# Zero multiplications on TensorE at two waits of a fused decoder layer

**Trace summary.** One profiled execution on the slowest core, in us unless ns is written; L12 is line 12 of the kernel. 1 busy time (PEld: TensorE's weight loads), 2 busy tenths in 40 slices (PEclk: granted clock), 3 DMA queues, 4 the chain that ended last, 5 costly groups with the idle time before them and its releaser, 6 DMA issues.

```text
span 1165.3 us, 30716 instructions
## 1 busy us (share of the span) xinstructions
PE 1100.4 (94%) x11415; PEld 558.4 (48%) x11415; DVE 575.0 (49%) x1821; ACT 893.0 (77%) x1369; POOL 131.5 (11%) x215
## 2 busy tenths in 40 slices
PE   7879999947999999999999999999999995999997
PEld 3547766633334444444444444444444442777775
DVE  7999999987221221312213113122131122788886
ACT  4657665747888989989899899899998994556654
POOL 1253566632000000000000000000000000000000
PEclk9999999979999999999999999999999997999999
DMA  4578999950321312212213122122131200000000
GB/s 159 181 273 320 415 397 395 371 232 1 89 81 57 111 57 74 93 56 85 82 56 112 56 81 86 56 94 73 59 109 56 81 31 2 1 15 7 7 15 15
DMA packets 32319, 132.23 MB, mean 113 GB/s; under 512 B 4384, under 2 KB 11532, under 8 KB 32140
## 3 DMA queue, kind: packets, MB, share of 16 engines
q1 hardware_dynamic: 32268, 131.62, 31.3%
HBM read 78.00 MB, written 53.61 MB: 113 GB/s over the span
## 4 chain that ended last, share of the span: by engine, by line
PE 74%; POOL 10%; issue 8%; DVE 6%; ACT 1%; POOLq 0%; DMA 0%; DVEq 0%; SPq 0%; ACTq 0%
PE ps L626 30%; PE ps L640 27%; PE ps L779 5%; PE ps L767 4%; PE ps L772 4%; POOL x_all L1058 4%; POOL arena L1049 3%; POOL x_all L1049 3%; PE ps L622 1%; PE ps L760 1%; PE ps L745 1%; DVE arena L1103 0%; DVE arena L1363 0%; PE ps L556 0%; POOLq L1048 0%
## 5 line engine op out<-in xcount | busy, mean ns | idle before, releaser
L968 ACT ACTIVATE arena<-ps 128x400 f32<-128x400 f32 (+4 forms) x864 | 610.1, 761 | 66.2 <-PE ps L626 37.2
L626 PE MATMUL ps<-arena 32*128 32x400 f32 (+1 forms) x3072 | 383.3, 544 | 1.0 <-issue 0.7
L640 PE MATMUL ps<-arena 128*18 128x200 f32 x6144 | 337.0, 336 | 3.5 <-issue 3.2
L640 PEld LDWEIGHTS ps<-arena 128*18 128x18 f32 x6144 | 142.2, 97 | 265.5 <-issue 118.9
L1414 DVE COPY arena<-ps 128x400 f32<-128x400 f32 x32 | 18.4, 574 | 379.1 <-PE ps L640 379.1
L626 PEld LDWEIGHTS ps<-arena 32*128 32x128 f32 (+1 forms) x3072 | 126.6, 177 | 131.7 <-ACT arena L968 104.0
L540 PEld LDWEIGHTS ps<-wv_s,arena 128*128 128x128 f32 (+1 forms) x768 | 88.9, 188 | 22.6 <-DMA arena<-ctxT_dram 10.0
L540 PE MATMUL ps<-wv_s,arena 128*128 128x128 f32 (+1 forms) x768 | 97.1, 280 | 2.1 <-DMA arena<-ctxT_dram 2.0
L545 PE MATMUL ps<-arena,wk_s 128*128 128x482 f32 (+1 forms) x192 | 85.1, 578 | 0.0
L1616 DVE SCALAR_TENSOR_TENSOR arena<-ps,arena 100x128 f32<-100x128 f32 x256 | 71.7, 343 | 23.5 <-PE ps L779 21.5
L779 PEld LDWEIGHTS ps<-arena 128*100 128x100 f32 x512 | 62.6, 167 | 17.9 <-issue 9.7
(11 more groups left out here) (170 smaller groups left out, 948.1 us busy)
## 6 DMA issues: line engine op xcount, KB each, us to landing
arena<-v_d SPq DMA_DIRECT2D x30, 864.0 KB, 4.5
arena<-ctxT_dram SPq DMA_DIRECT2D x32, 722.0 KB, 8.8
arena<-k_d SPq DMA_DIRECT2D x30, 722.0 KB, 4.1
v_d<-arena SPq DMA_DIRECT2D x22, 864.0 KB, 10.3
k_d<-arena SPq DMA_DIRECT2D x22, 722.0 KB, 11.1
v_d<-x_all SPq DMA_DIRECT2D x10, 864.0 KB, 11.5
k_d<-x_all SPq DMA_DIRECT2D x10, 722.0 KB, 12.3
arena<-xT_b_dram SPq DMA_DIRECT2D x1, 1600.0 KB, 9.7
```

Source lines behind the costliest of these rows:

```text
L626: return nc.tensor.matmul(ps[0:m, bank, 0:4 * T], kT[u][lo:lo + 32, t * 128:t * 128 + m], qbd[u][lo:lo + 32, :, :], start=True, stop=True)
L640: last = nc.tensor.matmul(ps[32 * j:32 * j + 2 * VW, ACC, un * 200:un * 200 + 200], vst[u][0:m, t, c:c + 2 * VW], pexp[t % 3][0:m, o:o + 200],
L968: nc.scalar.activation(pexp[t % 3][0:m, 4 * T * lo:4 * T * hi].rearrange("p (a n) -> p a n", a=hi - lo), ps[0:m, bank:bank + hi - lo, 0:4 ...
```

**Starting point.**

- time, median of 3 runs: 1166.17 us (1164.77 to 1166.95)
- profiled execution: its time / its span: 1167.11 us / 1165.3 us
- granted TensorE clock, mean: 0.975
- PE busy: 1100.4 us (94%)
- ACT busy: 893.0 us (77%)
- DVE busy: 575.0 us (49%)
- longest waits of PE: L584 for DVE L1349; L556 for DVE L1097: 16.2 us; 6.6 us

**Computes.**

```python
# 1: recurrent attention, a state per batch and head, over 100 steps
r = sigmoid(x_r @ W_r.T + b_r); k, v = x_k @ W_k.T + b_k, x_v @ W_v.T + b_v
g = silu(x_g @ W_g.T + b_g)              # x_r .. x_g: mixes of x and x shifted by a token
...                                      # scan over t gives wkv (B, T, H, D)
mean = wkv.mean(axis=(1, 3)); var = square(wkv - mean).mean(axis=(1, 3))
wkv_n = (wkv - mean) / sqrt(var + 1e-5) * gn_weight + gn_bias
x = layernorm(x + (wkv_n @ W_o.T + b_o) * g)
# 2: cross-attention, 16 heads of 8, keys and values from ctx_1024
x = layernorm(x + softmax(q @ k.T / sqrt(8)) @ v @ Wo + bo)
# 3: 8 experts of three layers, the two best are weighted
x = layernorm(x + sum_e cw[e] * (relu(relu(x @ w1[e]) @ w2[e]) @ w3[e] + b3[e]))
```

**Patch.** VectorE fills a 128x128 block with zeros as its first instruction. TensorE waits for that, multiplies the block by itself 11 times into a bank that nothing else uses then, and goes on to its wait for the mixed weights. Later, with `wog` ready, it waits for the group norm's statistics, does 16 such multiplications, and goes on to its wait for the turned result.

```diff
+        idle_set = sem("idle_set")
...
+        idle = view(over_ctx + S, 128)
+        WARM_FIRST, WARM_TAIL = 11, 16
...
         def _(pe):
+            def keep_busy(n):
+
+                for _ in range(n):
+                    nc.tensor.matmul(ps[:, 7, 0:128], idle[:, :], idle[:, :], start=True, stop=True)
+
+            pe.wait_ge(idle_set, 1)
+            keep_busy(WARM_FIRST)
...
             pe.wait_ge(wog_ready, 1)
+            pe.wait_ge(var_ready, 1)
+            keep_busy(WARM_TAIL)
             pe.wait_ge(wkv_ready, 2)
...
             dve.sem_inc(g_taken, 1)
+            V.memset(idle[:, :], 0.0).then_inc(idle_set, 1)
             link, n = chained(dve, chain, 0)
```

**Effect.** Run time stayed within half a per cent, down by 0.49%.

The changed kernel takes 1160.9 us (median of 7 runs, 1159.84 to 1163.35); the kernel before, measured beside it, 1167.04 us (7 runs, 1164.77 to 1169.53). The ratio is 0.9951, 95% interval 0.994 to 0.9961: 5.7 us gained, between 4.6 and 7.0 us. Of the profiled execution the time is 1162.07 us and the span 1160.3 us.

The account below looks back on a forecast made before the run. It held that TensorE's work bounds neither place; only its slow half-clock first work can be saved, with VectorE, GpSimd and ScalarE setting the pace behind. 1166.17 - 0.9 - 0.2 = 1165.1 us, rounded 1165.0, range 1163.2 to 1166.8.

Parts of the forecast that it names:

- Behind both places: After the start and after the statistics: other engines set the pace as before, so the savings of 0.9 and 0.2 us stay.
- Zeros behind the statistics: TensorE's wait for the turned result: 32 halves from near 252.6 us last 7.9 us at most, delaying nothing.
- That the clock rises meanwhile and survives until the projections: Behind the statistics: if the clock rises midway, about 2 us of idleness follow the zeros; it most likely survives.
- 0.85 us forecast: Behind the statistics: the first projection, which VectorE's gate waits for, falls from about 1.7 to 0.85 us.
- the stated way to the other side: Before the first scores: clock falls at another moment, each half-clock projection costs 0.85 us more; two without the gain: about 1168.0 us.
- 0.2 us at the start: Kernel start: warm projections come earlier, but VectorE may not turn the first before 15.16 us; 0.2 of at most 0.5 us.
- 1.1 us forecast in all: Both places together: 0.9 us behind the statistics and 0.2 us at the start.

Follow-up runs that it names:

- wider zeros: Changed kernel with 3 and 4 zero multiplications of 512 columns replacing 11 and 16 of 128, plus two semaphore increments: 1162.83 us, ratio 0.9961.

**Why the prediction was wrong.**

The prediction was 1165.0 us (its sum gives 1165.07) with a range of 1163.2 to 1166.8 us and "within 0.2%" as the likeliest outcome. Measured were 1160.9 us against 1167.04 us before, a gain of 5.7 us (ratio 0.9951, interval 0.994 to 0.9961).

**The main cause was not in the prediction at all.** The 27 multiplications lengthen TensorE's program by 108 instructions. Before, TensorE stopped for 3.22 us just behind the attention loop (15 passes of two batches each, in which it computes the cross-attention), between multiplications that wait for nothing, with one transfer of its instructions in the pause, and finished the tile at half clock: 5.23 us for what takes 0.87 us after. With increments of a semaphore in place of the zeros, so that the code stands where it stands after, the pause was gone and the kernel took 1162.87 us (ratio 0.9968, interval 0.9956 to 0.998): 3.7 of the 5.7 us. With the zeros kept and the code shifted on to 256 places behind where it stood before, the pause returned at the same multiplication with 3.21 us. With 30 increments it stayed, 2.19 us long, and with zeros at that same place of the code it was again 2.19 us. So the pause follows the place of the code and not TensorE's occupation, and comes back after a shift by 256. That it is a fetch of instructions is read from the one transfer of TensorE's instructions that goes with the pause in these traces; where the pause is gone, none shows there (after the change the next one begins at 977.0 us or later, behind the loop's exit at about 970 us). The Trainium skill, "Runtime: NRT & Kernel Launch", section "Instruction fetch mechanics", has instructions fetched in blocks of 256; the one shift by 256 agrees with that. With fixed blocks alone 30 more instructions would have moved the pause by 30 instructions; they moved it by 14, and why stays open.

The steps of the prediction, one by one:

- "Behind both places VectorE, GpSimd and ScalarE set the pace as before, so the gain is neither multiplied nor lost": this step failed. It carried the rest of the kernel over unchanged and so put the longer program of TensorE at nothing, without a reason, where it was worth 3.7 us (2.3 to 5.1). Nor do the other engines set the pace in the attention loop: TensorE was busy for 515.0 of the 515 us from 450 to 965 us, before and after. The row that told of the pause stood in the profile before: TensorE, one wait of 3.2 us put down to "issue", and the same 3.22 us in the chain of the work that ended last. A wait for nothing, once, next to a loop's exit, was the part of the time that a change of the program's length could move.
- Zeros behind the statistics start at about 252.6 us and end before 260.8 us, delaying nothing: right, 252.22 to 258.97 us. That the clock rises meanwhile and survives until the projections: right in the profiled execution. Two projections took 1.61 us in place of 3.01 us and VectorE's first gate gained 0.74 us on the statistics' end, with 0.85 us forecast. In another execution, with zeros behind the statistics alone, the clock fell again within these projections (0.50 from 262 to 264 us), and they took 2.53 us.
- That this gain is kept: not in the profiled execution. The clock fell again at about 268.7 us and was lower at the start of attention (0.73 against 0.82 in 285 to 304 us), so the first batch's sums came 0.91 us later than before. This was the stated way to the other side, and in this trace it happened, but it was far smaller than the pause. That the zeros caused it is not shown: in the one trace of each kernel the clock of 285 to 304 us was 0.91 with increments alone, 0.82 with wider zeros and 0.64 with zeros behind the statistics only.
- 0.2 us at the start: nothing, the first unit was turned at 15.17 us against 15.16 us.
- The zeros' worth over all runs, 1.1 us forecast in all, may have been undersized: it measured about 2.0 us by the ratios at either of two places of the code (medians 1162.83 us with zeros, 1164.41 us without; 1160.9 us and 1162.87 us). Each figure is uncertain by some 2 us, so 1.1 us is not refuted. The mean granted clock of all runs agrees in direction: 0.9787 with the zeros against 0.9768 with increments in their place, over 7 and 12 runs. Which stages give it stays open, since single traces differ by more: before the loop's exit the trace with increments alone was 1.97 us ahead of the kernel before, and the one with zeros behind the statistics alone 2.06 us behind it.

Also open: the kernel before had a second pause, 0.72 us in the first pass of the attention loop, that is gone with the change and with the increments as well. In the traces the two pauses and the half clock behind the longer one account for about 5.1 us, while padding alone gave 3.7 us in the mean ratio. Its runs spread from 1160.47 to 1165.85 us, and the slowest had the lowest clock (0.972 against 0.981), so I take the clock's chance to hide the rest; that was not tested.

**What to carry to other kernels.**

Adding or removing instructions on an engine moves all its later code, and with a loop in it that can give or take microseconds that have nothing to do with the change's purpose: look for single waits put down to "issue" near a loop's entry and exit before costing a change. To learn what added work is worth, compare it with padding of the same number of instructions, and choose padding whose own time fits into an idle stretch. And a gain from a warm clock at one place is to be followed up to the next idle stretches, and over several executions, as the clock may fall again there and single traces differ by more than the gain.

**What the runs showed of the hardware.**

- TensorE paused 3.22 us (code at the old place or 256 further) or 2.19 us (30 further) behind the exit of a loop of 1235 instructions, where the branch back is not taken, with one instruction transfer of 0.02 MB that began in the pause or, with 30 further, just before it; at 108 further it did not pause.
- The same loop repeated from 370 to 970 us without one transfer of TensorE's instructions.
- Increments of a semaphore are not free on TensorE: 108 took 17.01 us, 0.16 us each, so that padding of 148 made the kernel 6 us slower than before.
- The clock is not the same from run to run: with padding alone the mean granted clock lay between 0.972 and 0.981 over 12 runs, and the time between 1165.85 and 1160.47 us. Multiplications of zeros are enough for the clock to rise: in the changed kernel they began at 252.22 us at half clock, and the granted clock was 0.90 from 258 to 260 us and 1.00 from 260 to 262 us. The Trainium skill says in "TensorE: Matmul & The Clock Gate", section "What's actually happening", that the number of slow multiplications at a start varies from run to run. The traces agree as far as they go: the same 32 rows of zeros, begun at half clock after 6.93 and 6.45 us of idleness, took 6.75 us in one kernel and 6.35 us in another.
